# A written-out expert stage with deeper buffers, the zeroing of empty rows moved into the layers, and the combine put into the experts' block

### Which function is being tuned?

```python
h2 = _rmsnorm(x, ffn_norm_w)
topv, topi = jax.lax.top_k(h2 @ gate_w + gate_b, 4)       # 4 of 32 experts for each of 4096 tokens
gw = jax.nn.softmax(topv, axis=-1)
# for each expert e: acc += combine[:, e] * ((silu(h2 @ Wg[e]) * (h2 @ Wu[e])) @ W_down[e])
return x + acc
```

### What was edited?

The loops of the expert stage are written out: each engine has the 40 groups in its program. `xt` gets six buffers instead of four, `mine` and `dest` eight instead of four, `yo` four instead of two, each with a semaphore of its own. ScalarE signals each tile of `yo`, and GpSimd waits for each tile. The zeroing moves into `layers`: once the count is known with sequence 13, SyncE zeroes 640 rows behind each expert's last one, in 32 transfers, and GpSimd sends the rows of sequence 14 only when these have landed. The combine follows in the same block.

```diff
+PAD_SEQ = SEQS - 3
+PAD_ROWS = (SEQS - 1 - PAD_SEQ) * TOK + P
...
-        m["zeros"] = sb("zeros", [P, WIDE])
+        m["zeros"] = sb("zeros", [P, PAD_ROWS // P, WIDE])
...
+            sp.wait_ge(s["counted"], 1)
+            for e0 in range(0, EXPERTS, 8):
+                rows = nc.values_load_multi_w_load_instructions(
+                    m["pad_i"][0:1, e0:e0 + 8], engines=[sp.engine], min_val=0, max_val=ROWS - PAD_ROWS)[1]
+                for r in rows:
+                    sp.dma_start(m["xs"][bass.ds(r, PAD_ROWS), :].rearrange("(p k) d -> p k d", p=P),
+                                 m["zeros"][:]).then_inc(m["padded"], 16)
...
+                if B == PAD_SEQ:
+                    V.tensor_tensor(m["pad_i"][:], side_g[:, TPS * EXPERTS:(TPS + 1) * EXPERTS], m["base_e"][:],
+                                    ALU.add).then_inc(s["counted"], 1)
...
+                if i == 0 and B == PAD_SEQ + 1:
+                    pool.wait_ge(m["padded"], EXPERTS * 16)
...
+    XT, FOUND, YO = 6, 8, 4
...
-            zero_pads(sp, 0, s["padded_a"])
...
-            rows = first_rows(0)
-            sp.wait_ge(s["padded_a"], EXPERTS // 2 * 16)
-            sp.wait_ge(s["padded_b"], EXPERTS // 2 * 16)
...
+            def load(g):
+                first = nc.values_load_multi_w_load_instructions(
+                    row_i[0:1, g * GROUP:(g + 1) * GROUP], engines=[sp.engine], min_val=0, max_val=ROWS - P)[1]
...
+                if g >= XT:
+                    sp.wait_ge(s["xT_ps"], g - XT + 1)
+                    sp.wait_ge(s["pick"], g - XT + 1)
...
-            with pool.Fori(0, GROUPS // 4) as i:
-                for q in range(4):
-                    hold(pool, s["y"], i * 4 + (q + 1), s["held"])
-                    for j in range(GROUP):
-                        g_.indirect_dma_start(m["ys"], bass.IndirectOffsetOnAxis(ap=dest[:, q, j:j + 1], axis=0),
-                                              yo[:, q % 2, j, :], None).then_inc(sent[q % 2], 16)
+            for g in range(GROUPS):
+                for j in range(GROUP):
+                    pool.wait_ge(s["y"], g * GROUP + j + 1)
+                    g_.indirect_dma_start(m["ys"], bass.IndirectOffsetOnAxis(ap=dest[:, g % FOUND, j:j + 1], axis=0),
+                                          yo[:, g % YO, j, :], None).then_inc(sent[g % YO], 16)
...
             def find_sums(...):
-                if not isinstance(g, int) or g >= 4:
-                    v.wait_ge(sent[q % 2], g * 32 - (q % 2 + 2) * 32)
+                scattered(v, g - FOUND)
...
             def take_y(...):
-                        act_.wait_ge(sent[b], h * 32 - b * 32)
+                scattered(act_, g - YO)
```

More of the change, by code:

```diff
@@ L147, in program @@
         experts(m)
-        combine(m)
 FIRST_LOADS, X_LOADS, SMALL_LOADS, ATTN_LOADS, MOE_LOADS = 10, 2, 9, 5, 2
@@ L325, in _ @@
                 row = EXPERTS * REGION + j * P
-                sp.dma_start(m["xs"][row:row + P, :], m["zeros"][:]).then_inc(m["tail_zeroed"], 16)
+                sp.dma_start(m["xs"][row:row + P, :], m["zeros"][:, 0, :]).then_inc(m["tail_zeroed"], 16)
             sp.wait_ge(s["bias_in"], 3 * 16)
+            sp.wait_ge(s["counted"], 1)
[5 more added lines that the diff above has]
+                                 m["zeros"][:]).then_inc(m["padded"], 16)
         @block.tensor
@@ L595, in ranks @@
                     ins = mm(side_g[:, cols], m["before"][:], picked[:, t, :], start=False, stop=True)
+                if B == PAD_SEQ:
+                    cols = slice(TPS * EXPERTS, (TPS + 1) * EXPERTS)
+                    mm(side_g[:, cols], m["ones_bf"][:], m["masksum"][:], start=True, stop=False)
+                    mm(side_g[:, cols], m["ones_bf"][:], picked[:, 0, :], start=False, stop=False)
+                    ins = mm(side_g[:, cols], m["ones_bf"][:], picked[:, 1, :], start=False, stop=True)
                 ins.then_inc(s["rank_ps"], 1)
@@ L1196, in experts @@
 def experts(m):
-    nc, ident = m["nc"], m["ident"]
+    nc, ident, x = m["nc"], m["ident"], m["x"]
+    XT, FOUND, YO = 6, 8, 4
+    BUFS, LOADS = 4, 2
+    N = TILES // LOADS
     with ExitStack() as ctx:
@@ L1224, in experts @@
+        dest = sb("dest", [P, FOUND, GROUP], U32)
+        rows = sb("rows", [P, BUFS, LOADS, TOPK, D])
+        two, one = sb("two", [P, BUFS, LOADS, 2, D]), sb("one", [P, BUFS, LOADS, D])
+        res = sb("res", [P, BUFS, LOADS, D])
         p_x, p_h, p_y = ps("p_x", [P, 512]), ps("p_h", [P, 512]), ps("p_y", [P, 512])
         p_up = [ps(f"p_up{b}", [P, GROUP, 2 * DFF]) for b in range(2)]
-        s = {n: ctx.enter_context(nc.semaphore("e_" + n)) for n in
-             ("cnt_ps counted padded_a padded_b step placed rows_ps planned xT_ps xT up_ps act hid hidT_ps hidT y_ps y "
-              "eq pick mine dest held sent_a sent_b in_a in_b in_c in_d").split()}
@@ L1229, in experts @@
-        arrived = [s[n] for n in ("in_a", "in_b", "in_c", "in_d")]
-        sent = [s["sent_a"], s["sent_b"]]
+        s = {n: sem(n) for n in
+             "cnt_ps step placed rows_ps planned xT_ps xT up_ps act hid hidT_ps hidT y_ps y eq pick mine dest "
+             "halved added summed".split()}
+        arrived = [sem(f"arrived{b}") for b in range(XT)]
+        sent = [sem(f"sent{b}") for b in range(YO)]
+        loaded = [sem(f"loaded{b}") for b in range(BUFS)]
+        written = [sem(f"written{b}") for b in range(BUFS)]
@@ L1231, in experts @@
         block = ctx.enter_context(nc.Block())
-        FIRST = 6
-        BODIES = (GROUPS - 2 - FIRST) // 4
         def live(g):
[L1236 to L1262, removed]
+            return 0 <= g < GROUPS
+        def scattered(eng, g):
+            if g >= 0:
+                eng.wait_ge(sent[g % YO], (g // YO + 1) * GROUP * 16)
@@ L1282, in _ @@
-            rows = first_rows(0)
-            sp.wait_ge(s["padded_a"], EXPERTS // 2 * 16)
-            sp.wait_ge(s["padded_b"], EXPERTS // 2 * 16)
-            sp.wait_ge(m["tail_zeroed"], TAIL * 16)
-            for par in range(2):
-                sp.wait_ge(m["sent"][par], SEQS // 2 * TPS * TOPK * 16)
-            for q in range(4):
[L1289 to L1295, removed]
@@ L1296, in _ @@
-            for q in range(4):
-                sp.wait_ge(arrived[q], GROUPS // 4 * GROUP * 16)
+            def load(g):
+                first = nc.values_load_multi_w_load_instructions(
+                    row_i[0:1, g * GROUP:(g + 1) * GROUP], engines=[sp.engine], min_val=0, max_val=ROWS - P)[1]
+                if g == 0:
+                    sp.wait_ge(m["tail_zeroed"], TAIL * 16)
+                    for par in range(2):
+                        sp.wait_ge(m["sent"][par], SEQS // 2 * TPS * TOPK * 16)
+                if g >= XT:
+                    sp.wait_ge(s["xT_ps"], g - XT + 1)
+                    sp.wait_ge(s["pick"], g - XT + 1)
+                for j in range(GROUP):
+                    sp.dma_start(xt[:, g % XT, j, :], m["xs"][bass.ds(first[j], P), :]).then_inc(arrived[g % XT], 16)
@@ new lines, in _, with source @@
+            for g in range(GROUPS):
+                load(g)
+            def source(i):
+                return m["ys"][SPARE + i * LOADS * P * TOPK:SPARE + (i + 1) * LOADS * P * TOPK, :] \
+                    .rearrange("(t p k) d -> p t k d", p=P, k=TOPK)
+            for g in range(GROUPS - YO, GROUPS):
+                scattered(sp, g)
+            for i in range(N):
+                if i >= BUFS:
+                    sp.wait_ge(s["halved"], i - BUFS + 1)
+                sp.dma_start(rows[:, i % BUFS], source(i)).then_inc(loaded[i % BUFS], 16)
@@ L1304, in _ @@
                 send_pick(m, (SEQS - 1) % 2, c)
-            with pool.Fori(0, GROUPS // 4) as i:
-                for q in range(4):
-                    hold(pool, s["y"], i * 4 + (q + 1), s["held"])
-                    for j in range(GROUP):
-                        g_.indirect_dma_start(m["ys"], bass.IndirectOffsetOnAxis(ap=dest[:, q, j:j + 1], axis=0),
-                                              yo[:, q % 2, j, :], None).then_inc(sent[q % 2], 16)
-            for b in range(2):
-                pool.wait_ge(sent[b], GROUPS // 2 * GROUP * 16)
+            for g in range(GROUPS):
+                for j in range(GROUP):
+                    pool.wait_ge(s["y"], g * GROUP + j + 1)
+                    g_.indirect_dma_start(m["ys"], bass.IndirectOffsetOnAxis(ap=dest[:, g % FOUND, j:j + 1], axis=0),
+                                          yo[:, g % YO, j, :], None).then_inc(sent[g % YO], 16)
         @block.vector
@@ L1387, in find_dest @@
                 v.wait_ge(s["mine"], g + 1)
[L1388 to L1406, removed]
@@ L1408, in _, with hidden_turned @@
-            run(v, work)
+                V.tensor_tensor(dest[:, g % FOUND], mine[:, g % FOUND, :, 0], m["row_id"][:, g * GROUP:(g + 1) * GROUP],
+                                ALU.max).then_inc(s["dest"], 1)
+            def hidden_turned(g):
+                if not live(g):
+                    return
```

(218 more changed lines are left out.)

43 lines of the change are left out of this document (19 added, 24 removed).

### What does the profiler show before the change?

How to read it: one execution, slowest core, us unless ns; L and a number is a source line. 1 busy time by engine, 2 the same in 40 slices (tenths; PEclk the granted TensorE clock), 3 DMA queues, 4 the chain that set the end, 5 groups by cost and what they waited for, 6 DMA issues and landing times. The chain is left out here.

```text
span 1297.6 us, 22078 instructions
## 1 busy us (share of the span) xinstructions
PE 1074.1 (83%) x6353; PEld 726.1 (56%) x6354; DVE 849.2 (65%) x3025; ACT 630.5 (49%) x2211; POOL 484.6 (37%) x644
## 2 busy tenths in 40 slices
PE   4989999999999999999999999988826666766620
PEld 1545666666666666666666666555605565655520
DVE  3358887988879788797887978887632322222307
ACT  1027566565665656656565665655502333333310
POOL 2221224334243342423324343353142555555550
PEclk7699999999999999999999999999957888787865
DMA  5800000000000000000000000000033232322219
GB/s 144 251 1 1 2 2 18 6 15 16 4 19 3 17 12 8 18 2 19 10 10 19 1 18 10 10 19 16 8 102 88 77 89 79 85 78 76 68 40 323
DMA packets 65524, 57.91 MB, mean 45 GB/s; under 512 B 14962, under 2 KB 54803, under 8 KB 65427
## 3 DMA queue, kind: packets, MB, share of 16 engines
q1 hardware_dynamic: 49554, 33.81, 9.3%
q0 software_dynamic: 9216, 19.68, 4.6%
q10 hardware_dynamic: 6656, 3.25, 0.9%
HBM read 30.34 MB, written 26.35 MB: 44 GB/s over the span
## 5 line engine op out<-in xcount | busy, mean ns | idle before, releaser
L1101 POOL TENSOR_TENSOR l_t_cos<-l_t_cos,l_t_sin 128x512 f32<-128x512 f32 (+1 forms) x96 | 104.3, 1086 | 428.5 <-DVE l_t_sin L802 428.4
L966 ACT ACTIVATE l_prob<-l_score,l_nm 128x256 f32<-128x256 f32 (+1 forms) x512 | 213.6, 440 | 1.6 <-DVE l_nm L670 1.5
L1310 POOL DMA_INDIRECT expert_out<-e_yo,e_dest x160 | 153.2, 957 | 142.9 <-ACT e_yo L1436 98.2
L977 ACT COPY l_probT<-l_turned 128x512 f32<-128x512 f32 x192 | 112.9, 588 | 146.9 <-PE l_turned L366 140.0
L663 DVE TENSOR_REDUCE l_mx<-l_score 128x2 f32<-128x512 f32 (+1 forms) x192 | 131.5, 685 | 71.9 <-PE l_score L350 55.6
L94 POOL DMA_INDIRECT expert_rows<-h,slot x128 | 126.8, 991 | 42.8 <-issue 36.2
L652 DVE TENSOR_SCALAR l_prob<-l_prob,l_rec 128x256 f32<-128x256 f32 (+1 forms) x512 | 136.8, 319 | 6.8
L366 PE MATMUL l_turned<-ident_sb,l_prob 128*128 128x128 f32 x768 | 122.3, 282 | 19.7 <-DVE l_prob L652 18.3
L350 PE MATMUL l_score<-l_kpad,l_qT 128*128 128x512 f32 x256 | 130.7, 592 | 0.0
L382 PE MATMUL l_turned<-l_probT,l_vv 128*64 128x128 f32 x1536 | 126.4, 285 | 4.3 <-ACT l_probT L977 2.6
L382 PEld LDWEIGHTS l_turned<-l_probT,l_vv 128*64 128x64 f32 x1536 | 80.0, 136 | 68.1 <-ACT l_probT L977 41.5
(11 more groups left out here) (232 smaller groups left out, 2057.5 us busy)
## 6 DMA issues: line engine op xcount, KB each, us to landing
e_xt<-expert_rows SPq DMA_DIRECT2D x160, 70.0 KB
c_rows<-expert_out SPq DMA_DIRECT2D x16, 512.0 KB, 5.9
wup_sb<-in_wup SPq DMA_DIRECT2D x1, 4096.0 KB, 15.1
expert_rows<-zeros SPq DMA_DIRECT2D x48, 70.0 KB, 2.1
expert_out<-e_yo,e_dest POOLq DMA_INDIRECT x160
expert_rows<-h,slot POOLq DMA_INDIRECT x128
out_x<-c_res ACTq DMA_DIRECT2D x16, 128.0 KB, 5.7
expert_rows<-zeros ACTq DMA_DIRECT2D x16, 70.0 KB
```

What stands on the lines that cost most here:

```text
L966: ins = A_.activation(prob[:, b, cols], score[u % 3][:, cols], ACT.Exp, bias=nm[:, b, j:j + 1], scale=0.125, accum_out=sums[:, b, j:j + 1])
L977: A_.copy(probT[:, u % 2, :], turned[u % 2][:]).then_inc(s["probT"], 1)
L1101: g.tensor_tensor(t_cos[:, c % 2, 0:w], t_cos[:, c % 2, 0:w], t_sin[:, c % 2, 0:w], ALU.add).then_inc(s["added"], 1)
L1310: g_.indirect_dma_start(m["ys"], bass.IndirectOffsetOnAxis(ap=dest[:, q, j:j + 1], axis=0), yo[:, q % 2, j, :], None).then_inc(sent[q % 2] ...
```

### What were the times without the change?

| | us |
|---|---|
| median of 3 runs | 1308.23 (1307.91 to 1308.71) |
| profiled execution, its time | 1299.18 |
| its span | 1297.6 |
| busy in the span: TensorE matmul / VectorE / ScalarE / GpSimd | 1074.1 / 849.2 / 630.5 / 484.6 |
| GpSimd scatters of the experts (L1310), 160 of 957 ns | 153.2 busy, 142.9 idle before them |

### What was expected?

The prediction took a ring of waits to bound the expert groups, VectorE idling until the scatter of four groups ago landed. It summed 1308 - 57 - 10 + 5 - 3 = 1243 us, with 8 chances in 10 for 1230 to 1262 us.

### Faster or slower?

Run time went down by 2.4%.

The changed kernel takes 1276.96 us (median of 4 runs, 1272.93 to 1280.22), the kernel before 1308.47 us: a ratio of 0.976, with a 95% interval of 0.973 to 0.979. The change saves some 31 us, half of what was forecast. The profiled execution after took 1275.61 us, with a span of 1273.9 us. That of before took 1299.18 us, 9 us less than its median, so that the two traces differ by 23.7 us only; where a usual execution of before spends the other 8 us or so, no trace at hand shows. (Beside one of the experiments the kernel before took 1299.84 us too.)

A forecast was written before the change was run, and what follows sets the result against it.

The forecast's parts named there:

- The groups were to become GpSimd's, and to lose 57 us: Expert groups: with eight and four buffers GpSimd becomes the limit, taking away up to 62 us, counted as 57.
- The 202 us: Expert groups: GpSimd's time for 160 scatters, 0.96 us each and 0.30 us before the next; the stretch took 264.5 us.
- Loads 10 us earlier behind the last send: Between layers and experts: with the zeroing gone from there, the experts' loads can begin some 10 us earlier.
- Zeroing late by 5 us, between 0 and 10: Layers, before sequence 14's first send: GpSimd waits 0 to 10 us for the new zeroing, on the path; taken as 5.
- 10 - 5: Moved zeroing: the experts' loads begin 10 us earlier, less 5 us that GpSimd waits in the layers.
- the forecast's 10: Layers: upper end of GpSimd's wait, with 11.5 MB of zeroing taking 50 us at the old rate.
- Combine 3 us earlier: Between experts and combine: without the block's border the combine starts about 3 us earlier; its transfers stay.
- The way to the slower side: Experts: TensorE at clock 0.5 throughout needs at least 277 us, losing 13 us; time near 1315 us; slower overall 0.05.

### Why was the prediction wrong?

**The groups were to become GpSimd's, and to lose 57 us: this step failed.** It had said that VectorE's wait for the scatter of four groups ago bound the groups, that deeper buffers would take that wait away, and that 160 scatters at 1.26 us, 202 us, would then be the limit. The wait did go, but the stretch from the first scatter to the last fell from 263.4 to 247.6 us only. The main cause is that scatters issued close upon one another hold up TensorE's signals to VectorE and ScalarE by several microseconds at a time, and slow SyncE. In the groups of the changed kernel 69 of TensorE's 120 recorded signals came over 1 us after the end of their matmul, VectorE's and ScalarE's none. VectorE started its copies of the hidden values 3.7 us late in the mean, where three or more scatters had begun in the 4 us before, and 146 of SyncE's 751 instructions took some 0.7 us each. With half of the scatters left out none of these copies started over 1 us late, and a group took 3.9 us instead of 6.3. With all scatters, but 2.1 us apart, again none was late. Why rows of scatters do this to TensorE's signals stays open. With fewer instructions on SyncE, the rival for the limit, the kernel took 1272.95 us and the groups 245.3 us, so that it was not SyncE. The 202 us took an engine's own pace as free for the others; here the pace itself slows those that feed it. In the trace of before this could be seen: three waits whose signal no instruction had just sent ("remote") of 70.0, 55.2 and 40.3 us beside the one of 81.2 us that the forecast built on.

**The deeper buffers brought nothing, though they were the ground for the 57 us.** With the old depths put back alone the kernel took 1274.57 us. The forecast had also passed over the signal for each tile: with the old depths, a signal for each group instead made it 1286.13 us, 10 to 12 us slower. That leaves the writing out, at most some 5 us of the groups by one trace each. The Trainium skill, Runtime: NRT & Kernel Launch, Instruction fetch mechanics, says that a taken branch whose target lies outside the two pages held forces a fetch before execution goes on. The traces here do not show that as the gain: in the groups the queues that fetch instructions moved 4 packets with the loops and 22 with the loops written out.

**Loads 10 us earlier behind the last send: right.** They began 13.6 us after it and now begin 2.5 us after it, 11.1 us.

**Zeroing late by 5 us, between 0 and 10: the wait was within that, and small.** GpSimd waited 4.91 us before the first send of sequence 14, where it had waited 2.46 us for its slots. But that send came at 945.3 instead of 935.4; 3.5 us of this arose before the zeroing began, the rest in and behind the iteration beside it. Between executions of kernels that have the same layers it lay anywhere from 937.7 to 954.1, so one trace doesn't price it. The whole move is priced by the run that puts the zeroing back: 1283.72 against 1276.96 us, a gain of 6.8 us (8.7 us against the kernels before that ran beside each), where the forecast had 10 - 5. The sum behind the forecast's 10 had a slip: 2.3 MB in 11 us makes 55 us of 11.5 MB, not 50. From the first transfer (901.87) to GpSimd's send (945.29) it took 43 us.

**Combine 3 us earlier: right in kind, a little more.** From the last scatter to its first load 6.7 us became 2.3 us, 4.4 us, and its own 33 us stayed.

**The way to the slower side,** TensorE at half its clock for the whole stretch, did not come about: the granted clock rose from 0.81 to 0.84. (By its own terms that case adds up to 1318 us, not to 1315.) The clock was 0.99 with half of the scatters left out and 0.79 with all of them 2.1 us apart; neither run had late copies, so the clock doesn't go with the hold-ups alone.

Three other explanations are ruled out by the traces. The scatters' transfers were not late: each one's last packet came 1.9 us (median) after the scatter began, before and after. The Trainium skill, DMA: Bandwidth & Descriptors, Anatomy of one DMA, gives some 2.0 us plus the bytes at 436 GB/s; for 64 KB that is an estimate of 2.15 us, and the trace is close to it. Nor was GpSimd itself slowed: a scatter took 957 ns before and 961 ns after. The Trainium skill, SBUF — State Buffer, SBUF: two separate sides, warns that VectorE can lock GpSimd out of a shared port, so that GpSimd cannot write the descriptors of its DMAs; the even 0.96 us show none of that here. And it was not the fetching of instructions: the groups had 4 packets of it before with 16 of the 40 copies over 1 us late, and 22 both in the changed kernel, with 14, and with half of the scatters left out, with none.

### What carries over to other kernels?

An engine's time for one instruction times their number forecasts a stretch only if the others keep their pace while it runs in a row; look for waits that no instruction ended ("remote" here), in every stretch where GpSimd scatters row upon row, before deeper buffers are priced. A wait that ends last can give way to another on the same idle time: VectorE waited 81 us for landed scatters and 70 us for late signals before, and 114 us for late signals after. Finer signals (a tile instead of a group) were worth 10 to 12 us without a buffer more, and work that depends on a count that is known early can go beside earlier stages.

### What did the runs show of the hardware?

- With indirect scatters from GpSimd at 1.26 us in rows, TensorE's signals came late: 77 of 117 over 1 us after the matmul in the kernel before, 69 of 120 in the changed one, none of VectorE's or ScalarE's. VectorE's copies that wait for them started 3.4 and 3.7 us late in the mean in the two kernels, where three or more scatters had begun within 4 us (longest 7.0).
- SyncE slows with them: 115 of 287 of its instructions took some 0.7 us in the changed kernel, where three or more scatters had begun in the 4 us before.
- At 1.46 us this goes on (26 of 40 copies late); at 2.10 us it is gone (0 of 40 late, 4 of 754 slow). Pairs at 1.27 us with a pause behind each did no harm (0 of 40).
- The load on the DMA engines as a whole does not explain it: their share was 0.30 in that stretch, and 0.37 in the run with half of the scatters, which had no late start.
- It is not confined to the experts. Behind eight sends of tokens' rows in the layers, 1.27 us apart (902.24 to 911.24 in the changed kernel), ScalarE and VectorE waited 6.4 and 5.1 us for signals of TensorE that are named "remote"; before it was 4.2 and 5.7 us.
